# The next round's inputs are asked for ahead of the current round's stores on one DMA queue

## The diff under test

SyncE's program of the stage is reordered. The loads of round 0 are issued ahead of the loop. The loop runs seven times instead of eight, and each pass issues the loads of round j+1 first and then the stores of round j; the stores of the last round follow the loop. Every instruction keeps its wait: a load of round j+1 still waits for the centering matmul of round j that reads the same buffer. No other engine's program is changed, nor any buffer.

```diff
             sp.dma_start(params[:, :], dram["params_qkv"]).then_inc(params_loaded, 16)
-            with sp.Fori(0, N) as i:
+
+            def loads(i):
                 for s in STREAMS:
                     wait_before(sp, TE[s], i, "center")
                     sp.dma_start(h[s][:, :], dram["h0"][bass.ds(i * 2 + s, 1), :, :].rearrange("a p t -> (a p) t")).then_inc(h_in[s], 16)
+
+            def stores(i):
                 for s in STREAMS:
                     wait_now(sp, V[s], i, "bias3")
                     sp.dma_start(dram["tokens"][bass.ds(i * 4 + 2 * s, 2), :, :, :].rearrange("q p t c -> p q (t c)"),
...
                 for s in STREAMS:
                     wait_now(sp, S[s], i, "turned")
                     sp.dma_start(dram["qk"][bass.ds(i * 4 + 2 * s, 2), :, :].rearrange("q p t -> p q t"), qk[s][:]).then_inc(qk_out[s], 16)
+
+            loads(0)
+            with sp.Fori(0, N - 1) as j:
+                loads(j + 1)
+                stores(j)
+            stores(N - 1)
             for s in STREAMS:
                 sp.wait_ge(tok_out[s], 16 * N)
                 sp.wait_ge(qk_out[s], 16 * N)
```

## The computation

```
h    = tokens_ref(x, ...)                          # (32, 512, 64), in the scratch tensor h0
y    = (h - mean(h)) / sqrt(var(h) + 1e-5)         # over the 64 channels
qkv  = y @ w_qkv.T + b_qkv                         # 3 * 64 columns a token
# from here the next stages need: all of qkv (tokens), q and k turned (qk),
# and the sums over a sequence's tokens of q and k against each other (gram)
```

## The kernel as it stood

| | us |
|---|---|
| time before, median of 3 runs | 6423.88 (6423.62 to 6440.52) |
| profiled execution, its time | 6444.83 |
| profiled execution, its span | 6443.2 |
| stretch 828 to 1048 us (the qkv stage): PE busy | 139.89 of 220.00 |
| the same stretch: ACT busy | 56.46 |
| the same stretch: DVE busy | 41.60 |
| h load, issue to landing, median (least to most) | 3.4 (3.0 to 4.1) |

### One profiled run, no edit

How to read it: one execution, slowest core, us unless ns; L and a number is a source line. 1 busy time by engine, 2 the same in 40 slices (tenths; PEclk the granted TensorE clock), 3 DMA queues, 4 the chain that set the end, 5 groups by cost and what they waited for, 6 DMA issues and landing times. The chain is left out here.

```text
span 6443.2 us, 87658 instructions
## 1 busy us (share of the span) xinstructions
PE 5460.9 (85%) x26599; PEld 3224.7 (50%) x26599; DVE 3212.4 (50%) x4804; ACT 3121.5 (48%) x4629; POOL 2385.8 (37%) x1678
## 2 busy tenths in 40 slices
PE   3656563699999999999999999989744899979999
PEld 1222232577777777777777777733211333333333
DVE  4555513355555555555555555522343344446666
ACT  1333321466666666666666666646401344434443
POOL 6777500454455455455445445400032122210000
PEclk8777776899999999999999999989877899989999
DMA  1111122111111111111111111011001100000000
GB/s 43 34 36 33 25 103 85 56 51 47 49 47 48 48 47 53 46 47 54 47 48 50 47 49 47 28 34 36 27 26 55 40 20 20 18 35 20 18 16 15
DMA packets 200729, 265.54 MB, mean 41 GB/s; under 512 B 79776, under 2 KB 84256, under 8 KB 199872
## 3 DMA queue, kind: packets, MB, share of 16 engines
q1 hardware_dynamic: 181600, 243.32, 12.5%
q0 software_dynamic: 18688, 17.07, 1.4%
HBM read 202.53 MB, written 57.74 MB: 40 GB/s over the span
## 5 line engine op out<-in xcount | busy, mean ns | idle before, releaser
L1486 PE MATMUL attn_logits<-attn_psi_high,attn_fq_high 128*128 128x512 f32 (+1 forms) x3072 | 1323.0, 431 | 69.3 <-POOL attn_psi_low L1201 56.5
L1201 POOL TENSOR_TENSOR attn_psi_low<-attn_psi,attn_psi_high 128x1536 fp32r<-128x1536 f32 x256 | 894.3, 3494 | 1231.9 <-ACT attn_psi_high L1278 1231.9
L1380 DVE TENSOR_REDUCE attn_nmax<-attn_logits 128x1 f32<-128x512 f32 x1024 | 705.4, 689 | 1286.5 <-PE attn_logits L1486 1278.4
L1486 PE MATMUL attn_logits<-attn_psi_high,attn_fq_low 128*128 128x512 f32 (+1 forms) x3072 | 1211.1, 394 | 0.0
L1486 PE MATMUL attn_logits<-attn_psi_low,attn_fq_high 128*128 128x512 f32 (+1 forms) x3072 | 1210.5, 394 | 0.0
L1288 ACT ACTIVATE attn_prob<-attn_logits,attn_nmax 128x512 f32<-128x512 f32 x1024 | 702.0, 686 | 824.6 <-DVE attn_nmax L1380 823.8
L1366 DVE SCALAR_TENSOR_TENSOR attn_psi<-attn_fk,attn_coef_c,attn_psi 128x512 f32<-128x512 f32 (+1 forms) x768 | 699.6, 938 | 100.2 <-POOL attn_fk L1181 51.8
L1486 PEld LDWEIGHTS attn_logits<-attn_psi_high,attn_fq_high 128*128 128x128 f32 (+1 forms) x3072 | 578.4, 188 | 332.5 <-issue 123.2
L1486 PEld LDWEIGHTS attn_logits<-attn_psi_high,attn_fq_low 128*128 128x128 f32 (+1 forms) x3072 | 576.9, 188 | 134.9
L1486 PEld LDWEIGHTS attn_logits<-attn_psi_low,attn_fq_high 128*128 128x128 f32 (+1 forms) x3072 | 583.6, 190 | 106.4 <-issue 15.1
L1437 PE MATMUL attn_turning<-sb_params_attn,attn_prob 128*128 128x128 f32 x4096 | 616.8, 272 | 5.8 <-ACT attn_prob L1288 3.1
(11 more groups left out here) (391 smaller groups left out, 7416.4 us busy)
## 6 DMA issues: line engine op xcount, KB each, us to landing
attn_raw<-qk SPq DMA_DIRECT2D x128, 128.0 KB
attn_raw<-qk SPq DMA_DIRECT2D x128, 112.0 KB
tokens<-qkv_qkv SPq DMA_DIRECT2D x16, 768.0 KB, 3.4
attn_raw<-qk SPq DMA_DIRECT2D x128, 96.0 KB
attn_raw<-qk SPq DMA_DIRECT2D x128, 80.0 KB
token_emb<-hash_tables,token_idx POOLq DMA_INDIRECT x512, 2.4
qk<-qkv_qk SPq DMA_DIRECT2D x16, 512.0 KB
attn_raw<-qk SPq DMA_DIRECT2D x128, 64.0 KB
```

Of the source, the lines that this page charges most:

```text
L1201: nc.gpsimd.tensor_tensor(psi_lo[g % 2][:, :, :], psi[g % 2][:, :, :], psi_hi[g % 2][:, :, :].bitcast(F32), ALU.subtract).then_inc(psi_low ...
L1380: nc.vector.tensor_reduce(nmax[:, g % 2, t:t + 1], L[t][:, :], AX, ALU.max, negate=True).then_inc(maxes.sem, 1)
L1486: last = nc.tensor.matmul(L[t][:, :], a[n % 2][0:w, c, tt], b[g % 2][0:w, c, :], start=c == 0 and b is psi_hi and a is fq_high, stop=c == ...
```

## Measured

The edit saved 0.87% of the run time.

The kernel after takes 6376.18 us (median of 4 runs, 6372.01 to 6381.07), the one before 6428.07 us over its runs beside it (6423.62 to 6440.52). The ratio is 0.9913, with a 95% interval of 0.9898 to 0.9927: faster by 0.9%. That is some 52 us by the medians and 56 us by the ratio (47 to 66 by its interval); a ratio here is not the quotient of the two medians, which would be 0.9919.

A forecast was written before the change was run, and what follows sets the result against it. No engine was taken as full: a chain through TensorE, ScalarE and VectorE, joined between rounds by the load of h, bounds the qkv stage. Seven joints at about 6 us make 42 us: 6423.9 - 42 = 6382 us, range 6369 to 6400.

The forecast's parts named there:

- The load's wait sets the joint, and all of it goes: Between qkv rounds TensorE waits 6.4 us for the load of h; issuing it early gains 5 to 6 us a joint.
- the 3 us of the load: At each joint, the load of h's own time, said to leave the path together with the wait behind the stores.
- TensorE's jump back costs 0.3 to 1 us that the wait had hidden: At each joint, TensorE's loop jump, hidden by the wait before, was estimated to take 0.3 to 1 us off the gain.
- The first square finds ScalarE still copying, which costs little: At a round's start ScalarE copies until 938.9; the matmul needs 1.1 to 2.1 us before the square anyway, so little cost.
- From the first centering to the first normalization the clock brings up to 1 us a round: Without idle time TensorE's clock may stay above 0.50; the 7.2 us stretch at a round's head shrinks by up to 1 us.
- The sum: For the whole kernel, seven joints at about 6 us make 42 us: 6423.9 - 42 = 6382 us.
- a clock that stays up all the way: Favourable case for the qkv stage: with TensorE's clock up throughout, the gain is 52 us instead of 42.
- The way to the other side: TensorE's jump back takes the whole 6 us, moved code and earlier loads disturb: 6445 us; chance of slower 0.02.

## Afterwards

### Why the prediction was right

**The main cause.** Before the change TensorE stood idle for 6.3 us between two rounds of the stage, because SyncE asked for the next inputs only after it had issued the last store. The request came 2.8 us after TensorE's last product, and 3.5 us more passed from it to the first matmul that reads the load (means of seven). With the next round's loads asked for at the head of each round, 16 to 18 us before they are needed, the seven idle times went from 44.35 us to none. That is 44.9 of the 53.0 us that the stage lost in all, and of the 50.3 us that it lost behind its first round. With the loop reshaped but the old order kept the kernel took 6424.4 us, as before (ratio 0.9993); with the loads early but TensorE made to wait for the last store's landing in the same place, it took 6424.4 us as well (0.9994), 38.6 us of idle time being back at the joints and the slow clock behind them.

**The load's wait sets the joint, and all of it goes: right.** A half measure confirms the sizing. With the loads issued ahead of the last two of six stores the idle time shrank to 2.4 us a joint, as worked out beforehand, and the kernel took 6400.8 us. One size in it was taken from the shortest row: the 3 us of the load are 3.2 to 3.9 us in the kernel before (mean 3.5), and part of them is what the stores ahead have in flight. A load with none of them in flight landed 2.6 us after its issue, against 3.4 us in the kernel before. This made no difference to the sum, which counts the idle time as a whole.

**TensorE's jump back costs 0.3 to 1 us that the wait had hidden: wrong.** After the change centering begins at 913.75, and the last product of the round before it ends at 913.83 by the modelled ends, so the jump costs TensorE nothing that shows. The prediction took 5 to 6 us a joint, and 6.4 us were gained (44.87 over 7). On SyncE's queue a jump does show: 0.65 us lie between the last store's issue and the next load's with the jump between them, and 0.30 us in the reshaped loop with the old order, where no jump lies there.

**The first square finds ScalarE still copying, which costs little: right.** ScalarE's copies end at 915.43, and the squares of the next round begin at 915.31. In the kernel before with six filler matmuls at the end of each round, where ScalarE was free, the stretch from centering to the first qkv matmul took 5.99 us a round; after the change it takes 6.40 us, both at full clock there. So it costs 0.4 us a round.

**From the first centering to the first normalization the clock brings up to 1 us a round: wrong for that stretch, and right for the round only by luck.** The granted clock was 0.50 (1.2 GHz) in the centering that followed the idle time, and is 1.00 (2.4 GHz) now that TensorE comes from its last product without a pause. The stretch that the prediction named took 7.22 us and takes 5.58 us in the rounds looked at, 1.6 us less. From centering to the first qkv matmul 10.7 us were gained over seven rounds, 1.5 us each. Then 5.3 us were given back in the rest of these rounds, a term that the prediction does not have: the qkv matmuls of the seven rounds take 39.9 us against 30.1 before (7.1 us in two rounds, 5.5 us in four, and 3.84 us, as at full clock, in one), and gram 33.3 against 36.7. The net is 0.8 us a round (5.4 over 7), inside the 1 us because a larger gain met a loss that was not foreseen. The first round was 2.7 us shorter as well, but it was just as short with the reshaped loop and the old order, in a kernel as slow as before, and with the filler matmuls and the loop not reshaped, so this is no gain of the change. "TensorE: Matmul & The Clock Gate" of the Trainium skill (section "What's actually happening") names the same two levels and calls the slow one the idle state; the trace agrees at the joint (0.50 after 6 us idle, 1.00 without it). The name does not fit the qkv matmuls after the change, where the measurement decides: 0.52 over 7.00 us of which TensorE was busy for 6.99. What places the half clock there these runs leave open.

**The sum.** 42 us were predicted, and 52 us measured by the medians: 6376.2 us, inside 6369 to 6400. A joint brought 7.2 us (6.4 us idle and 0.8 us net of clock, 50.3 us over seven), where the prediction counted 6. Of that gap 0.3 to 1 us is the loop jump that cost nothing. The prediction gives 52 us for a clock that stays up all the way; that the measured gain is 52 us too is chance, as the clock did not stay up. Its base helped as well: it started from 6423.9 us, and the kernel before took 6428.1 us beside the change, so the time came out 6 us from the forecast and the gain 10 us.

**The way to the other side.** The prediction's strongest case against itself was that TensorE's jump back takes the whole 6 us and that moved code and earlier loads cost something besides (6445 us). A dear jump back did not show up, nor any cost of moved code: with the loop reshaped and the old order in it the ratio was 0.9993 (0.998 to 1.0007).

### What to carry to other kernels

A queue that is issued in program order delays a load by every wait that stands ahead of it, and by what the stores ahead have in flight (here the waits put the request 2.8 us after TensorE's last product, and the stores in flight added some 0.8 us): put a load at the place where its buffer comes free, before stores whose data come late, even if it is needed only a round later. To size the gain, take from the timeline the idle time at the joint, and look whether another engine is still busy there. Then look at the matmuls just behind the idle time: if they run at half clock, part of their time goes too, but some of it comes back as slow matmuls elsewhere in the round, so do not count all of it: here half came back.

### What the runs showed of the hardware

Six filler matmuls whose results are overwritten made the old kernel faster, by 15 us in the rows of seven rounds and 0.15% in the timed runs (interval 0.03% to 0.28%): the time behind an idle stretch depends on the clock that the idle stretch costs. A pause of about 1 us there (0.73 to 1.13 us) left the clock of the centering at 1.00, behind each of 5.5 to 6.7 us the centering took 3.7 to 3.8 us (the windows looked at have a clock of 0.50), and pauses of 2.1 to 2.7 us gave anything between: centering took 1.98 us in one round and 3.42 us in another.

A load of 256 KB landed 2.6 us (median) after its issue with no store of the stage in flight, 3.4 us behind two stores of 512 KB, and 3.8 us behind the same two when issued 0.35 us closer to them.

Also, removing idle time did not remove the slow stretches, it moved them. In the kernel after TensorE is busy for 6.99 us of 7.00 in one run of qkv matmuls (900.20 to 907.20), at a clock of 0.52.
